# Sparse MLP of a decoder: the last pair's up product into a store without its thresholds, beside the last counts, and the multiplication in quarters

## Chip, cores and metric

One Trainium2 chip, one of its cores. The metric is the device time of one execution of the whole program in microseconds, the median of three runs. The engines are TensorE (PE), VectorE (DVE), ScalarE (ACT), GpSimd (POOL) and SyncE (SP), which issues the DMAs.

## The reference, cut to what matters

The program is a decoder of two layers on x of 16 batches x 128 rows x 1024. Six stages follow one another; the change lies in the fourth, a gated MLP that keeps half of its gate's values:

```python
x = x + _L1_attn_ref(_layernorm(x), w_gate, w_up, w_down)

def _L1_attn_ref(x, w_gate, w_up, w_down):        # I = 2752
    s = silu(einsum('bsh,ih->bsi', x, w_gate))
    k = int(0.5 * I)
    _, idx = top_k(-abs(s), k)                    # the k smallest magnitudes of each row
    s = s.at[rows, idx].set(0.0)
    s = s * einsum('bsh,ih->bsi', x, w_up)
    return einsum('bsi,hi->bsh', s, w_down)
```

## The kernel before, in words

`sparse_mlp` (L1858) works on pairs of batches, j = 0 to 7: 256 rows, in two tiles p = 0, 1 of 128 partitions. Pairs 2 to 5 run in a loop, the others are written out (`each_step_peeled`); `half` is j modulo 2, and `left` is 2 where two more pairs follow, 1 for pair 6, 0 for pair 7. Each pair has these parts:

- The **gate product** of pair j + 1 and the **up product** of pair j, one behind the other on TensorE. Each is in four steps (`STEPS`), q = 0 to 3, of seven products (a Strassen scheme) of 344 columns (`WIDE`), in PSUM banks 4 to 7 by turns. A product is 8 records in the trace. ScalarE copies the first product of a step out of its bank (`gate_p1`, `up_p1`), VectorE combines the others into four parts (`combine`, L2157, seven operations a step). TensorE may write a product when the bank of the product four ahead of it has been released (`bank_free`).
- The **threshold**: 32 counts (`COUNTS`) in a bitwise search for each row's median magnitude. For each count VectorE counts 1248 columns of both tiles (L2098) and ScalarE the other 1504 (L2367); then VectorE forms the next trial value from both. `sizes` (L2145) and `keep` (L2151) set what is below the threshold to zero.
- The **multiplication** of the kept values s with the up product. For pairs 1 to 7 it is GpSimd's `weigh` (L2033), a part at a time, while the up product runs; each part counts up `h_ready`. So the threshold must be known before the up product begins, and the up product's parts are short-lived buffers u1, t22, u3, u2. Pair 0 has no threshold by then: its up product goes whole into `first_up`, which is the memory of sT (the transposed h), and VectorE multiplies it in afterwards, one whole tile at a time (L2290).
- The **turns**: twelve groups of transposes of s on TensorE (`turn_h`, L2516), copied into sT by ScalarE (`h_taken`, L2379, L2380). The first eight (`EARLY`) run inside the up product for pairs 1 to 7, behind it for pair 0; the other four in the down product.
- The **down product** (L2545), seven products of 22 records of 512 columns, with sums of sT parts on GpSimd (`h_sums`, L2039 to L2050). VectorE (`y_add`, L2218, and L2223 to L2232) and GpSimd (`y_add`, L2056) add it to x. GpSimd's additions count up `y_added`; the first copy of the next up or gate product waits for it.
- All weights come through a ring of seven slots, loaded by SP in the order of use; SP also stores pair j - 1 behind the eighth load of pair j's up product.

The counts of pair j + 1 are spread: in the loop 23 (`COUNTS_EARLY`) lie in pair j's up and down product and nine in the gate product of pair j + 2. For pair 7 there is no gate product of a pair 8, so in pair 6's body (left = 1) all 32 run. Nine of them stand between the last combinations of the down product and VectorE's last `y_add`:

```python
counts = iter(range(COUNTS_BEHIND_FIRST if first else COUNTS_EARLY if left == 2 else COUNTS if left else 0))
...
some_next(2)
y_sixth(j)
some_next(COUNTS)
y_add(j, D3, 0, 1).then_inc(y_taken, 1)
```

In pair 7's body the threshold is applied between two combinations of the first up step (`not left and q == 0`). Behind the stage, `autocorrelation` begins with a barrier of all engines.

Of the kernel before, what the change touches and what calls it, by code (L numbers as in the profile page):

```python
# [6 lines left out]
ALU = mybir.AluOpType  # L7
# [1769 lines left out]
I = 2752  # L1777
# [55 lines left out]
EARLY = 8  # L1833
# [24 lines left out]
def sparse_mlp(nc, carry, x_in, x_out, w_gu, w_sums, w_down, w_down_sums):  # L1858
# [5 lines left out]
    with ExitStack() as ctx:  # L1864
# [70 lines left out]
        with nc.Block() as block:  # L1935
# [78 lines left out]
            def _(pool):  # L2014
# [51 lines left out]
                def body(j, half, left):  # L2066
                    if not is_first(j):
                        for q in range(STEPS):
                            weigh(j, half, q)
# [11 lines left out]
            def _(v):  # L2081
# [118 lines left out]
                def first_up_step(q, between):  # L2200
                    outs = [first_up[:, p, b * WIDE:(b + 1) * WIDE]
                            for p, b in ((0, 2 * q), (1, 2 * q + 1), (1, 2 * q), (0, 2 * q + 1))]
                    step(0, q, outs, up_first, up_full, up_taken, between)
# [38 lines left out]
                def body(j, half, left):  # L2242
                    first, second = is_first(j), isinstance(j, int) and j == 1
                    done = 0 if first else COUNTS_BEHIND_FIRST if second else COUNTS_EARLY if left else COUNTS
# [7 lines left out]
                    if first:  # L2252
# [3 lines left out]
                        for q in range(STEPS):  # L2256
                            first_up_step(q, lambda at: some(1))
# [4 lines left out]
                    elif left:  # L2262
                        apply = [lambda: sizes(half, 0), lambda: keep(half, 0), lambda: sizes(half, 1), lambda: keep(half, 1)]
                        late = iter([*range(done + 1, COUNTS), *apply])
# [10 lines left out]
                        some(1)  # L2275
                        v.wait_ge(y_added, 4 * j)
                        for q in range(STEPS):
                            gate_step(j + 1, 1 - half, q, next_late)
# [8 lines left out]
                    if first:  # L2287
                        for p in range(2):
                            part = s[:, 2 * half + p, :]
                            nc.vector.tensor_tensor(part, part, first_up[:, p, 0:I], ALU.mult)  # L2290
                        v.drain().then_inc(h_ready, 4 * STEPS)
                    counts = iter(range(COUNTS_BEHIND_FIRST if first else COUNTS_EARLY if left == 2 else COUNTS if left else 0))
# [7 lines left out]
                    if not first:  # L2300
                        for q in range(STEPS):
                            weighed(j, q)
                            if not left and q == 0:
                                threshold()
                                sizes(half, 0)
                                keep(half, 0)
                                sizes(half, 1)
                                v.wait_ge(y_added, 4 * j)
                                up_step(j, q, lambda at: keep(half, 1) if at == 0 else None)
                            else:  # L2310
                                up_step(j, q, lambda at: some_next(1))
# [23 lines left out]
            def _(act):  # L2335
# [15 lines left out]
                def up_p1(j, q):  # L2351
# [1064 lines left out]
```

## Time and profile before

| | us |
|---|---|
| three runs | 4442.09, 4445.93, 4455.78; median 4445.93 |
| profiled execution | 4457.43 |
| its span | 4455.6 |
| TensorE busy | 4082.1 (92%) |
| VectorE busy | 2882.5 (65%) |
| ScalarE busy | 1845.8 (41%) |
| GpSimd busy | 815.8 (18%) |
| matmuls of gate and up product, L2466 | 1063.6 in 3584 records |
| matmuls of the down product, L2545 | 533.7 in 1232 records |

Busy times are those of the whole span and say nothing of one stretch. The timeline of an engine gives for each group of instructions the start, the time from the first start to the last end, the engine, line and operation, the tiles, the count and, in brackets, how long the engine was idle before it and which instruction of which engine ended that.

### The profile page before, as it was taken

How to read it: one execution, taken by the hardware profiler on the slowest of the kernel's cores; microseconds unless marked ns; L12 is line 12 of the kernel's file. 1: busy time of each engine (PE TensorE's matmuls, PEld its weight loads, DVE VectorE, ACT ScalarE, POOL GpSimd, SP SyncE). 2: the span in 40 equal slices, each digit the busy share in tenths (PEclk: the TensorE clock that was granted, in tenths of full speed). 3: DMA queues.
4: the chain of work that ended last, by engine and by line, in shares of the span. 5: the costliest groups of instructions: out<-in, count | busy, mean ns of one | idle time of the engine just before them, and what ended most of it. 6: DMA issues, size and time to landing. Idle time of an engine off the chain costs nothing. (4 is left out here: it accounts for less than half of the span.)

```text
span 4455.6 us, 60319 instructions
## 1 busy us (share of the span) xinstructions
PE 4082.1 (92%) x19106; PEld 2320.1 (52%) x19106; DVE 2882.5 (65%) x6268; ACT 1845.8 (41%) x3555; POOL 815.8 (18%) x636
## 2 busy tenths in 40 slices
PE   8999999898987999988688999999999987899899
PEld 4555554565664555455345565555656443444454
DVE  4555454566565544428888988888888834888532
ACT  3333343455554111016566655555565611333100
POOL 0000000211111455520111121203021220100243
PEclk9999999899998899999899999999999988999999
DMA  3001010322222233487477888888989776444221
GB/s 141 29 28 42 28 38 27 112 92 88 87 97 84 98 158 158 185 311 259 165 278 236 314 295 312 291 309 284 330 282 315 275 238 221 153 132 141 89 100 66
DMA packets 206054, 767.54 MB, mean 172 GB/s; under 512 B 22641, under 2 KB 40434, under 8 KB 203762
## 3 DMA queue, kind: packets, MB, share of 16 engines
q1 hardware_dynamic: 205810, 764.41, 49.4%
q8 instruction: 138, 2.26, 0.2%
q14 instruction: 106, 0.87, 0.1%
HBM read 654.75 MB, written 84.41 MB: 166 GB/s over the span
## 5 line engine op out<-in xcount | busy, mean ns | idle before, releaser
L2466 PE MATMUL g_ps<-g_ring,g_xT 128*128 128x344 f32 x3584 | 1063.6, 458 | 91.3 <-ACT g_u L2355 37.6
L2466 PEld LDWEIGHTS g_ps<-g_ring,g_xT 128*128 128x128 f32 x3584 | 685.8, 192 | 460.2 <-ACT g_u L2355 38.7
L2545 PE MATMUL g_ps<-g_ring,g_sT 128*128 128x512 f32 (+1 forms) x1232 | 533.7, 593 | 4.6 <-ACTq L2381 3.0
L2367 ACT ACTIVATE g_spare_act<-g_high,g_small 128x1504 bf16<-128x1504 uint16 x256 | 394.3, 1541 | 311.8 <-DVE g_small L2125 193.3
L2367 ACT ACTIVATE g_spare_act<-g_low,g_small 128x1504 bf16<-128x1504 uint16 x256 | 394.2, 1541 | 167.2 <-DVE g_small L2125 153.5
L2545 PEld LDWEIGHTS g_ps<-g_ring,g_sT 128*128 128x128 f32 (+1 forms) x1232 | 232.3, 190 | 293.7 <-issue 290.4
L2098 DVE TENSOR_SCALAR_CACHE_REDUCE g_spare<-g_low,g_small 128x1248 uint16<-128x1248 uint16 x256 | 376.5, 1508 | 8.6 <-issue 4.9
L2098 DVE TENSOR_SCALAR_CACHE_REDUCE g_spare<-g_high,g_small 128x1248 uint16<-128x1248 uint16 x256 | 376.3, 1507 | 2.3 <-issue 1.1
L624 PE MATMUL a_ps<-a_wqkv,a_xT 128*128 128x512 f32 x768 | 339.0, 595 | 0.0
L560 ACT ACTIVATE a_probs<-a_ps,a_nmax 128x128 f32<-128x128 f32 x512 | 180.8, 365 | 215.3 <-DVE a_nmax L469 207.0
L2157 DVE TENSOR_TENSOR g_u<-g_u,g_ps 128x344 f32<-128x344 f32 x276 | 138.3, 510 | 160.4 <-PE g_ps L2466 127.7
L624 PEld LDWEIGHTS a_ps<-a_wqkv,a_xT 128*128 128x128 f32 x768 | 143.3, 191 | 162.7 <-issue 162.7
L665 PE MATMUL a_ps<-a_wo,a_oT 128*128 128x512 f32 x512 | 226.5, 595 | 0.8 <-ACTq L590 0.8
L1709 PE MATMUL m_ps<-k_wa,m_xT 128*128 128x512 f32 x448 | 199.4, 606 | 5.5 <-DVE m_h L1544 3.5
L2033 POOL TENSOR_TENSOR g_s<-g_s,g_u 128x344 f32<-128x344 f32 x84 | 79.4, 946 | 674.2 <-DVE g_u L2157 674.2
L466 DVE TENSOR_REDUCE a_nmax<-a_ps 128x4 f32<-128x512 f32 x128 | 88.0, 687 | 176.7 <-PE a_ps L636 172.1
L3250 PE MATMUL r_ps<-k_wbase,r_xT 128*128 128x512 f32 x448 | 200.5, 594 | 1.3 <-issue 1.0
L948 DVE TENSOR_REDUCE w_nmax<-w_ps 128x4 f32<-128x316 f32 x256 | 112.4, 480 | 133.0 <-PE w_ps L1169 124.6
L1709 PE MATMUL m_ps<-m_wb,m_hT 128*128 128x512 f32 x448 | 196.6, 594 | 1.5 <-ACT m_hT L1630 0.8
L1089 ACT ACTIVATE w_pT<-w_ps 79x512 f32<-79x512 f32 x256 | 138.4, 587 | 68.5 <-PE w_ps L1180 61.0
L1180 PE MATMUL w_ps<-k_ident,w_sc 128*79 128x128 f32 x1024 | 146.7, 288 | 18.6 <-ACT w_pT L1089 18.6
L665 PEld LDWEIGHTS a_ps<-a_wo,a_oT 128*128 128x128 f32 x512 | 94.8, 190 | 111.1 <-issue 107.6
(299 smaller groups left out, 6085.9 us busy)
## 6 DMA issues: line engine op xcount, KB each, us to landing
g_ring<-w_sums SPq DMA_DIRECT2D x256, 688.0 KB, 4.9
g_ring<-in_w_gu SPq DMA_DIRECT2D x192, 688.0 KB, 4.9
g_ring<-w_down_sums SPq DMA_DIRECT2D x160, 512.0 KB, 4.6
g_ring<-in_w_down SPq DMA_DIRECT2D x120, 512.0 KB, 4.5
x<-k_xr SPq DMA_DIRECT2D x80, 512.0 KB, 2.9
k_xn<-x SPq DMA_DIRECT2D x80, 512.0 KB, 5.4
k_xr<-x SPq DMA_DIRECT2D x64, 512.0 KB, 6.0
m_blocks<-in_w_gu SPq DMA_DIRECT2D x16, 1376.0 KB, 9.0
```

What stands on the lines that cost most here:

```text
L560: done = nc.scalar.activation(probs[:, h, g, r, :], PS[:, bank, r * P:(r + 1) * P], ACT.Exp, bias=nmax[:, h, g, r:r + 1], scale=HD ** -0.5 ...
L624: done = nc.tensor.matmul(PS[:, bank, :], xT[:, slot, c, :], wqkv[:, c, i * BANK:(i + 1) * BANK], start=(c == 0), stop=(c == DC - 1))
L665: done = nc.tensor.matmul(PS[:, bank, :], oT[:, slot, c, :], wo[:, c, half * BANK:(half + 1) * BANK], start=(c == 0), stop=(c == DC - 1))
L1089: nc.scalar.activation(pT[0:NK, odd, g, :], PS[0:NK, 4 + g % 2, :], ACT.Exp).then_inc(pT_ready, 1)
L1180: done = nc.tensor.transpose(PS[0:NK, 4 + g % 2, i * P:(i + 1) * P], sc[:, odd, g, i, :], ident[:, :])
L1709: last = nc.tensor.matmul(PS[:, bank, :], a[:, of, c, :], w[:, by, c, :], start=(c == 0), stop=(c == HC - 1))
L2098: nc.vector.tensor_scalar(spare[:, p, :], keys[:, p, 0:DVE_COLS], trial[:, p:p + 1], None, ALU.is_ge, ALU.add, accum_out=counted[:, p:p + 1])
L2157: nc.vector.tensor_tensor(out, sums, PS[:, bank_of(q, k), 0:WIDE], ALU.add).then_inc(taken, 1)
L2367: nc.scalar.activation(spare_act[:, p, :], keys[:, p, DVE_COLS:I], ACT.Sign, scale=-1.0, bias=trial[:, p:p + 1], accum_out=signs[:, p:p + 1])
L2466: last = nc.tensor.matmul(PS[:, bank, 0:WIDE], xT[:, half, a, c, :], ring[:, slot, c * WIDE:(c + 1) * WIDE], start=(c == 0), stop=(c == HC ...
L2545: last = nc.tensor.matmul(PS[:, DOWN_BANK[k], :], sT[0:q, DOWN_PRODUCTS[k][0], c + h, :], ring[0:q, slot, h * BANK:(h + 1) * BANK], start= ...
L3250: last = nc.tensor.matmul(PS[:, bank, :], xT[:, odd, of, c, :], wb[:, by, c, :], start=(c == 0), stop=(c == HC - 1 and k not in R_RAISED))
```

## The change

- Pair 6's body runs 23 counts for pair 7, like the loop's bodies, on VectorE and ScalarE.
- Pair 7's up product no longer uses `up_step` and `weigh`. It runs as pair 0's does, with `whole_up_step` (the former `first_up_step`, now with j) into the store `first_up`, and in the twelve places between its combinations stand the last nine counts, then `sizes` and `keep` of both tiles (the thirteenth item behind the product). Since the store is sT's memory, VectorE first waits for the end of pair 6's down product.
- For pairs 0 and 7 VectorE multiplies in quarters of 688 columns, tile by tile, and gives `h_ready` after each quarter, where pair 0 had two multiplications of 2752 columns and one signal. The early turns of both pairs wait for one quarter more than they read, since their copies overwrite the store.
- ScalarE and TensorE run pair 7's eight early turns behind the up product, as for pair 0.

```diff
@@ -2064,7 +2064,7 @@
                 def body(j, half, left):
-                    if not is_first(j):
+                    if left and not is_first(j):
                         for q in range(STEPS):
                             weigh(j, half, q)
                     h_sums(j, False)
@@ -2197,10 +2197,10 @@
-                def first_up_step(q, between):
+                def whole_up_step(j, q, between):
                     outs = [first_up[:, p, b * WIDE:(b + 1) * WIDE]
                             for p, b in ((0, 2 * q), (1, 2 * q + 1), (1, 2 * q), (0, 2 * q + 1))]
-                    step(0, q, outs, up_first, up_full, up_taken, between)
+                    step(j, q, outs, up_first, up_full, up_taken, between)
@@ -2241,7 +2241,7 @@
-                    done = 0 if first else COUNTS_BEHIND_FIRST if second else COUNTS_EARLY if left else COUNTS
+                    done = 0 if first else COUNTS_BEHIND_FIRST if second else COUNTS_EARLY
@@ -2254,14 +2254,14 @@
-                            first_up_step(q, lambda at: some(1))
+                            whole_up_step(0, q, lambda at: some(1))
                     elif second:
                         ...
-                    elif left:
+                    else:
                         apply = [lambda: sizes(half, 0), lambda: keep(half, 0), lambda: sizes(half, 1), lambda: keep(half, 1)]
-                        late = iter([*range(done + 1, COUNTS), *apply])
+                        late = iter([*range(done + 1 if left else done, COUNTS), *apply])
@@ -2272,10 +2272,16 @@
-                        some(1)
+                        if left:
+                            some(1)
                         v.wait_ge(y_added, 4 * j)
+                        if not left:
+                            v.wait_ge(down_read, READS * j)
                         for q in range(STEPS):
-                            gate_step(j + 1, 1 - half, q, next_late)
+                            if left:
+                                gate_step(j + 1, 1 - half, q, next_late)
+                            else:
+                                whole_up_step(j, q, next_late)
                         for _ in range(COUNTS):
                             next_late(None)
@@ -2284,12 +2290,15 @@
-                    if first:
-                        for p in range(2):
-                            part = s[:, 2 * half + p, :]
-                            nc.vector.tensor_tensor(part, part, first_up[:, p, 0:I], ALU.mult)
-                        v.drain().then_inc(h_ready, 4 * STEPS)
-                    counts = iter(range(COUNTS_BEHIND_FIRST if first else COUNTS_EARLY if left == 2 else COUNTS if left else 0))
+                    if first or not left:
+                        for q in range(STEPS):
+                            for p in range(2):
+                                n = slice(2 * q * WIDE, 2 * (q + 1) * WIDE)
+                                part = s[:, 2 * half + p, n]
+                                nc.vector.tensor_tensor(part, part, first_up[:, p, n], ALU.mult)
+                            v.drain().then_inc(h_ready, 4)
+
+                    counts = iter(range(COUNTS_BEHIND_FIRST if first else COUNTS_EARLY if left else 0))
@@ -2297,18 +2306,10 @@
-                    if not first:
+                    if left and not first:
                         for q in range(STEPS):
                             weighed(j, q)
-                            if not left and q == 0:
-                                threshold()
-                                sizes(half, 0)
-                                keep(half, 0)
-                                sizes(half, 1)
-                                v.wait_ge(y_added, 4 * j)
-                                up_step(j, q, lambda at: keep(half, 1) if at == 0 else None)
-                            else:
-                                up_step(j, q, lambda at: some_next(1))
+                            up_step(j, q, lambda at: some_next(1))
@@ -2405,27 +2406,27 @@
-                    if first:
+                    if first or not left:
                         for q in range(STEPS):
-                            up_p1(j, q)
+                            if q == 0 and not left:
+                                act.wait_ge(y_added, 4 * j)
+                            up_p1(j, q, False)
                             some(3)
                     some(COUNTS)
 
-                    counts = iter(range(COUNTS_BEHIND_FIRST if first else COUNTS_EARLY if left == 2 else COUNTS if left else 0))
+                    counts = iter(range(COUNTS_BEHIND_FIRST if first else COUNTS_EARLY if left else 0))
                     ...
-                    if first:
+                    if first or not left:
                         for n in range(EARLY):
                             h_taken(j, n)
@@ -2497,16 +2498,17 @@
-                        if m % NP == P5 and not is_first(j):
+                        if m % NP == P5 and left and not is_first(j):
                             for n in TURN_IN_UP.get(m // NP, ()):
-                                turn_h(j, half, n)
+                                turn_h(j, half, n, False)
 
-                def turn_h(j, half, n):
+                def turn_h(j, half, n, whole):
                     ...
-                    pe.wait_ge(h_ready, 4 * STEPS * j + 4 * (STEPS if n >= EARLY else q + 1))
+                    needed = STEPS if n >= EARLY else min(q + 2, STEPS) if whole else q + 1
+                    pe.wait_ge(h_ready, 4 * STEPS * j + 4 * needed)
@@ -2524,9 +2526,9 @@
-                    if is_first(j):
+                    if is_first(j) or not left:
                         for n in range(EARLY):
-                            turn_h(j, half, n)
+                            turn_h(j, half, n, True)
```

## Rows read from the trace of the kernel before

**Rows 1.** The page's first line.

```profile
span 4455.6 us, 60319 instructions
```

**Rows 2.** Timeline of TensorE, end of pair 6 and pair 7 (columns as told above).

```profile
3544.22 9.42 PE L2466 MATMUL g_ps<-g_ring,g_xT 128*128 128x344 f32 x32
3583.08 4.85 PE L2466 MATMUL g_ps<-g_ring,g_xT 128*128 128x344 f32 x8 [29.44 <-ACT g_u L2355]
3589.94 18.15 PE L2466 MATMUL g_ps<-g_ring,g_xT 128*128 128x344 f32 x56 [2.01 <-DVE g_u L2157]
...
3608.80 16.36 PE L2466 MATMUL g_ps<-g_ring,g_xT 128*128 128x344 f32 x56
...
3648.22 9.61 PE L2545 MATMUL g_ps<-g_ring,g_sT 128*128 128x512 f32 x22
...
3659.20 56.83 PE L2545 MATMUL g_ps<-g_ring,g_sT 128*128 128x512 f32 x132
```

**Rows 3.** Busy time by stretch, then granted clock, DMA share, GB/s.

```profile
3560.00:3570.00 10.00, 0.00 (x0) 0.00 (x0) 8.98 (x21) 7.95 (x12) 0.00 (x0) 0.50 0.00 0
```

**Rows 4.** Timeline of VectorE, end of pair 6.

```profile
3545.48 1.51 DVE L2098 TENSOR_SCALAR_CACHE_REDUCE g_spare<-g_low,g_small 128x1248 uint16<-128x1248 uint16 x1
...
3549.33 1.51 DVE L2098 TENSOR_SCALAR_CACHE_REDUCE g_spare<-g_low,g_small 128x1248 uint16<-128x1248 uint16 x1
...
3580.46 0.69 DVE L2218 TENSOR_TENSOR k_xr<-k_xr,g_ps 128x512 f32<-128x512 f32 x1
```

**Rows 5.** Timelines of ScalarE and of GpSimd in the same stretch.

```profile
3582.57 0.46 ACT L2355 ACTIVATE g_u<-g_ps 128x344 f32<-128x344 f32 x1 [3.17 <-POOL k_xr L2056]
...
3547.10 1.27 POOL L2056 TENSOR_TENSOR k_xr<-k_xr,g_u 128x512 f32<-128x512 f32 x1 [0.19 <-issue]
```

**Rows 6.** Timeline of VectorE in pair 6's body, gate product.

```profile
3351.71 0.51 DVE L2157 TENSOR_TENSOR g_u<-g_u,g_ps 128x344 f32<-128x344 f32 x1 [0.19 <-issue]
...
3366.03 0.51 DVE L2157 TENSOR_TENSOR g_s<-g_u,g_ps 128x344 f32<-128x344 f32 x1
...
3393.85 1.59 DVE L2145 TENSOR_SCALAR g_high<-g_s 128x2752 uint32<-128x2752 uint32 x1
...
3406.96 3.08 DVE L2151 SCALAR_TENSOR_TENSOR g_s<-g_high,g_thr,g_s 128x2752 f32<-128x2752 f32 x1
```

**Rows 7.** Timeline of TensorE, up product of pair 0.

```profile
2087.34 60.72 PE L2466 MATMUL g_ps<-g_ring,g_xT 128*128 128x344 f32 x200 [5.36 <-DVE g_s L2157]
```

**Rows 8.** Timeline of TensorE, gate product in pair 6's body.

```profile
3351.34 14.15 PE L2466 MATMUL g_ps<-g_ring,g_xT 128*128 128x344 f32 x48 [0.95 <-ACT g_u L2344]
3366.60 53.76 PE L2466 MATMUL g_ps<-g_ring,g_xT 128*128 128x344 f32 x185 [1.12 <-DVE g_s L2157]
```

**Rows 9.** Timelines of VectorE, TensorE and ScalarE, pair 0's multiplication and after.

```profile
2182.79 5.96 DVE L2290 TENSOR_TENSOR g_s<-g_s,g_sT 128x2752 f32<-128x2752 f32 x2
...
2188.83 4.95 PE L2516 MATMUL g_ps<-k_ident,g_s 128*128 128x128 f32 x30 [40.77 <-DVEq L2291]
2195.75 9.71 PE L2545 MATMUL g_ps<-g_ring,g_sT 128*128 128x512 f32 x22 [1.97 <-ACTq L2381]
...
2288.92 67.56 PE L2466 MATMUL g_ps<-g_ring,g_xT 128*128 128x344 f32 x224 [13.31 <-ACT g_u L2344]
...
2189.98 0.60 ACT L2380 ACTIVATE g_sT<-g_ps 128x512 f32<-128x512 f32 x1 [17.83 <-PE g_ps L2516]
```

**Rows 10.** Waits of VectorE from 2190 to 2290: total, times, longest.

```profile
DVE g_small L2123 <- ACTq L2369: 2.4, 2, 1.2
...
DVE k_xr L2218 <- PE g_ps L2545: 1.9, 2, 1.0
DVE g_u L2223 <- PE g_ps L2545: 1.1, 1, 1.1
```

**Rows 11.** Timeline of all engines, beginning of pair 0's down product.

```profile
2194.38 3.16 POOL L2039 TENSOR_TENSOR g_sT<-g_sT 128x1408 f32<-128x1408 f32 x1 [219.12 <-ACTq L2381]
2195.01 0.08 DVE L2098 DVE_READ_ACCUMULATOR g_spare<-g_high,g_small 128x1 f32 x1
2195.01 2.56 DVE L2117 TENSOR_SCALAR g_small<-g_small 128x2 f32<-128x2 f32 x1
```

More of the change, by code:

```diff
@@ L2349, in down_p1, with up_p1 @@
                     nc.scalar.activation(y1, PS[:, DOWN_BANK[D1], :], ACT.Copy).then_inc(y_first, 1)
-                def up_p1(j, q):
-                    if q >= 2 and not is_first(j):
+                def up_p1(j, q, weighed):
+                    if q >= 2 and weighed:
                         act.wait_ge(h_ready, 4 * STEPS * j + 4 * (q - 1))
@@ L2391, in body @@
                     first, second = is_first(j), isinstance(j, int) and j == 1
-                    done = 0 if first else COUNTS_BEHIND_FIRST if second else COUNTS_EARLY if left else COUNTS
+                    done = 0 if first else COUNTS_BEHIND_FIRST if second else COUNTS_EARLY
                     counts = iter(range(done, COUNTS))
@@ L2425, in body @@
                         for q in range(STEPS):
-                            if q == 0 and not left:
-                                act.wait_ge(y_added, 4 * j)
-                            up_p1(j, q)
+                            up_p1(j, q, True)
                             some_next(COUNTS_IN_UP - 1)
@@ L2551, in body @@
                                 for m in range(EARLY, len(TURNS)):
-                                    turn_h(j, half, m)
+                                    turn_h(j, half, m, False)
                             if k == X_AT_DOWN and left == 2:
```

## The prediction

> **What bounds the kernel now.** I read four views in this order: the page for the span, TensorE's timeline of the sparse MLP for its gaps, the timelines of VectorE, ScalarE and GpSimd for what ends each gap, and the waits by engine. The profiled execution has a span of 4455.6 us [rows 1]; its own time is 4457.43 us, 1.8 us more, and that is 11.5 us above the median of the runs (4445.93). I sum against the profiled execution and take the difference off the median.
>
> In the last pair (index 7), the weighed down product of pair 6 ends and TensorE runs four products of pair 7's up product from 3544.22 to 3553.64. Then it stands for 29.44 us until ScalarE has copied the first product out of its bank, and after the next one for another 2.01 us [rows 2]. During the gap the granted clock is 0.50, that is 1.2 GHz [rows 3]. The 8 records behind the gap take 4.85 us, where at the pace of 56 records in 16.36 us they take 2.34; the next 56 take 18.15, not 16.36 [rows 2]. So the gap also costs 2.51 + 1.79 = 4.3 us of clock. The whole loss is 29.44 + 2.01 + 4.3 = 35.7 us.
>
> What ends the gap: ScalarE's copy waits for y_added, which GpSimd gives when it has added the last part of pair 6's output; that waits for VectorE's last addition (L2218). VectorE reaches it only at 3580.46, because nine counts for pair 7 stand ahead of it, from 3545.48 on; one count takes 3549.33 - 3545.48 = 3.85 us, nine 34.7 [rows 4, 5]. The last down product was done by 3544.22 [rows 2]. So VectorE's counts, not data, hold the stretch.
>
> **The last pair, part by part.** (a) Pair 6's body now takes 23 counts of pair 7, not 32, on both engines. VectorE's last addition moves to 3545.5 and ends at 3546.2. GpSimd still adds two other parts in that moment, the second from 3547.10, 1.27 us each [rows 5], then the last: y_added is complete at about 3549.9. ScalarE's copy of product 1 follows at 3550.4, before TensorE wants the bank back at 3553.64. Gap gone.
>
> (b) The nine counts go into the twelve places between the combinations of pair 7's up product, three a step. Nothing is saved on VectorE: it is a question of cover. A step with three counts took VectorE from 3351.71 to 3366.54 in pair 6's gate product, 14.8 us [rows 6]; TensorE needs 16.36 us for the seven products of a step [rows 2]. The latest bank is released 22.8 us after the start of a step's first product (7.0 for three products, then 14.8 and, my estimate, 1 of hand-over), and the product that takes it over starts at 23.4 (ten products at 2.34): 0.6 us to spare. Two bounds: the whole up product of pair 0, built the same way, ran 200 records in one piece at 60.72 us, 2.43 us a product with its slow start in it [rows 7]; pair 6's gate product with counts lost 0.95 and 1.12 us at its start, where VectorE came late from a count [rows 8]. Pair 7 has no count ahead of it, so I take no stall, with 0 to 2.1 us (and 1 us more a step if the 0.6 doesn't hold) for the range. The up product then ends at 3544.22 + 4 x 16.36 = 3609.7.
>
> (c) The thresholds. The first sizes fits behind the first two combinations of the last step (3601.3), keep behind the fourth; with 1.59 us for a sizes, 3.08 for a keep [rows 6] and 0.51 for each combination I get: keep 0 to 3609.1, sizes 1 to 3611.3, last combination to 3611.9, keep 1 to 3615.0. This is T.
>
> (d) The multiplication leaves GpSimd (16 multiplications beside TensorE) and comes to VectorE, exposed. Two whole parts took 5.96 us in pair 0, 2.98 each [rows 9]; a combination of 344 columns takes 0.51 [rows 6]. A line through both gives 0.16 us + 1.03 ns a column, so 0.86 us for 688 columns, and eight make 6.9 us. The bounds are 5.96 (nothing fixed) and 7.7 (eight drains of 0.1 besides); I take 6.9, a quarter in 1.72. The Trainium skill (VectorE: DVE Perf Modes, section The TRN2 errata) says that an operation on SBUF pays a fixed latency once per instruction, so that small tiles pay it each time, which speaks against quarters; its table entry of 58 cycles plus the columns would give an estimate of 0.78 us a piece and 6.2 in all, 0.7 less than the rows' line.
>
> (e) The turns. With whole stores, turns 0 and 1 wait for two quarters (T + 3.4), 2 to 5 for three (T + 5.2), 6 and 7 for all (T + 6.9). In pair 0 of before they began when both parts were multiplied, 2188.83, ScalarE's first copy began at 2189.98, and the down product at 2195.75: 6.92 us from first turn to down product, set by eight copies in a row on ScalarE [rows 9]. Begun at T + 3.4 the chain is through at T + 10.3; the last quarter (T + 6.9, then two turns and two copies, 2.4 us) is 1 us ahead of that. So the down product begins at 3615.0 + 10.3 = 3625.3, where it began at 3648.22 [rows 2]: **22.9 us**. If nothing overlapped it were T + 6.9 + 6.92 = 3628.8: 19.4. If the clock were up for the turns, about 1 us better: 24. The down product itself, to 3716.03, and what is behind it keep their length. Late turns, sums on GpSimd and the ring loads run beside it as before.
>
> (f) Queues. SP stores pair 6 behind the eighth up load: it waits there for GpSimd's last addition, now 3549.9. The next load could go when the second product is done (3548.9), so it is 1 us late, with some 14 us before its product is due (3562.9). The loads of the up product come without the pause; the steady stages have the same pace. Cost 0, some 2 us if the ring ran dry.
>
> **Pair 0.** Only quarters and earlier turns change. T0 = 2182.79. Before, the down product began at T0 + 12.96; by (d) and (e) it begins at T0 + 10.3: 2.6 us earlier. But VectorE bounds what follows: TensorE stands 13.31 us at the next gate product for a copy behind VectorE's last addition [rows 9]. So what counts is what VectorE gets: it finishes the multiplication 0.9 us later, and in the down product it waited 1.1 + 1.9 us for TensorE and 2.4 for ScalarE [rows 10], of which the first 1.2 was for ScalarE's copies. 3.0 + 1.2 - 0.9 = 3.3, capped by TensorE's own 2.6. I take **2.5 us**, bounds -1 and +4.
>
> One row speaks on the lower bound. A small VectorE operation (L2117) took 2.56 us while GpSimd's first sum (L2039, 3.16 us) ran [rows 11]. GpSimd's sum comes some 2.6 us earlier now, beside the two operations of begin. The Trainium skill (SBUF — State Buffer, section Who interferes with whom) states that a two-port VectorE operation and a GpSimd one take the shared pair as an exclusive lock, the other being blocked; the 2.56 agrees. By that rule the loss moves from one operation to another of the same stretch, with at most 0.6 us more (3.16 against 2.56).
>
> **Sum.** 22.9 + 2.5 = 25.4 us. The profiled execution would take 4457.43 - 25.4 = 4432.0, the median 4445.93 - 25.4 = **4420.5 us**.
>
> **Rivals.**
> 1. The counts don't hide: the 0.6 us of (b) is used up by ScalarE's copy, which stands behind three counts, and TensorE waits 1 to 2 us in each of four steps. For: small slack. Against: pair 0's up product. Price 4 to 8 us: 4424 to 4429. Chance 0.12.
> 2. The tail doesn't overlap: turns and copies run behind the last quarter. For: ScalarE takes the copies one by one. Price 3.6 us in pair 7, 2.6 in pair 0: 4427. Chance 0.12.
> 3. The change doesn't do what it says: something else than the counts holds pair 7's first copy, such as y_added or the ring, and the gap stays, while (d) and (e) are added behind it. Then the multiplication's exposed tail (about 15 us from the end of the up product) meets the removed counts' 34.7 only in part: gain under 13, 4433 to 4446. For: SP and GpSimd are close to each other at 3550. Against: each has its work done by then in the rows. Chance 0.06.
> 4. The other side, slower: TensorE stands from 3609.7 to T + 3.4 = 3618.4, runs 30 short transposes with pauses, and the clock stays at 1.2 GHz in the down product. Each matmul then costs 0.86 in place of 0.43 (56.83 us for 132 records, [rows 2]). It takes 25.4 / 0.43 = 59 slow records of 154 to eat the gain, and all 154 give 66 us: 4487. Against: behind the 29.44 us gap only some 8 records were fully slow [rows 2]. Chance 0.03.
> The forecast keeps 0.67.
>
> **Chances and range.** A measurement of this kernel can tell about 0.3%, 13.3 us, from no change. Forecast and rivals 1 and 2 are all faster by more; rival 3 is mostly within: faster 0.90, same 0.07, slower 0.03. The bounds of the forecast itself: last pair 19.4 to 24.4, pair 0 from -1 to 4, so 4418 to 4428; with rivals 1 and 2, and 4 us of scatter of a median of three (runs 4442.09 to 4455.78) toward each side, 4412 to 4432.
>
> **What would show it.** Right: no gap behind pair 7's fourth up product; the up product in about 65.5 us with counts beside it; VectorE's eight short multiplications in about 7 us; a gap of some 15 us with transposes in it ahead of the down product, which begins about 81 us after the up product; pair 0's down product 10 us after keep. Wrong: waits between up products for VectorE or ScalarE (rival 1), a tail over 19 us (rival 2), a granted clock of 0.5 well into the down product (rival 4), or the gate product of pair 2 not earlier by 2 us against pair 0's keep.

## The result, and the profile after

The changed kernel takes 4431.74 us (median of eleven runs, 4423.1 to 4435.71). The kernel before, run eleven times beside it, takes 4455.19 (4442.09 to 4460.9); its first three runs, the ones shown ahead of the prediction, had given 4445.93. The ratio is 0.9948 with an interval of 0.9939 to 0.9957, which is 23.2 us (19 to 27) of 4455.19. The forecast was 25.4 us and 4420.5 us: the gain comes within about 2 us of it, the time is 11.2 us above it.

The first two lines of the page of the changed kernel, beside [rows 1]:

```profile
span 4426.5 us, 60323 instructions
...
PE 4077.6 (92%) x19106; PEld 2318.2 (52%) x19106; DVE 2888.0 (65%) x6282; ACT 1845.5 (42%) x3555; POOL 797.7 (18%) x620
```

GpSimd runs 16 operations fewer (620, 636 before), the multiplications of pair 7; VectorE runs 14 more. TensorE's busy time falls by only 4.5 us: what went was idle time.

The span is 29.1 us shorter, more than the stage gave. I split it by three marks of TensorE's timeline: the first matmul of the stage's first gate product, the first of pair 7's up product (called S below), and the last of pair 7's down product. The first to the last is the **stage length**. Before: 1933.40 to 3716.03, 1782.63 us; after: 1927.81 to 3685.63, 1757.82. So the stage gave 24.81 us. Ahead of it lie another 5.6 us, in code that the change leaves alone, and behind it 1.3 us were lost. The last section comes back to those.

TensorE's timeline after, pair 0's tail and pair 7, beside [rows 2, 9]:

```profile
2180.98 6.13 PE L2518 MATMUL g_ps<-k_ident,g_s 128*128 128x128 f32 x30 [38.28 <-DVEq L2299]
2188.11 9.71 PE L2547 MATMUL g_ps<-g_ring,g_sT 128*128 128x512 f32 x22 [1.00 <-ACTq L2382]
...
2280.98 67.19 PE L2467 MATMUL g_ps<-g_ring,g_xT 128*128 128x344 f32 x224 [13.00 <-ACT g_u L2345]
...
3536.83 64.94 PE L2467 MATMUL g_ps<-g_ring,g_xT 128*128 128x344 f32 x224
3610.43 6.49 PE L2518 MATMUL g_ps<-k_ident,g_s 128*128 128x128 f32 x30 [8.66 <-DVEq L2299]
3617.72 9.71 PE L2547 MATMUL g_ps<-g_ring,g_sT 128*128 128x512 f32 x22 [0.80 <-ACTq L2382]
...
3628.80 56.83 PE L2547 MATMUL g_ps<-g_ring,g_sT 128*128 128x512 f32 x132
```

Pair 7's up product is now one piece, 224 records in 64.94 us, where [rows 2] shows the first 152 in four pieces, with 29.44 us behind the first and 2.01 us behind the second; turns stood between the later ones. What is new is the 8.66 us in front of the turns. S is 3536.83; the down product begins at S + 80.89 (before S + 104.00), and its 132 records take the same 56.83 us as before. From S to the end of the down product it was 171.81 us and is 148.80: **23.0 us**. Of pair 0: the down product begins 2.05 us sooner after the stage's start (260.30, 262.35 before), the next gate product 2.35 us sooner (353.17, 355.52). From there to S 0.25 us are lost again: 23.0 + 2.05 - 0.25 = 24.8.

VectorE's timeline after, the multiplication of pair 0 and pair 7 from its last addition for pair 6:

```profile
2177.46 6.99 DVE L2298 TENSOR_TENSOR g_s<-g_s,g_sT 128x688 f32<-128x688 f32 x8
...
3538.42 0.68 DVE L2218 TENSOR_TENSOR k_xr<-k_xr,g_ps 128x512 f32<-128x512 f32 x1
3544.07 0.51 DVE L2157 TENSOR_TENSOR g_u<-g_u,g_ps 128x344 f32<-128x344 f32 x1 [4.97 <-PE g_ps L2467]
...
3603.75 3.08 DVE L2151 SCALAR_TENSOR_TENSOR g_s<-g_high,g_thr,g_s 128x2752 f32<-128x2752 f32 x1
3606.91 7.00 DVE L2298 TENSOR_TENSOR g_s<-g_s,g_sT 128x688 f32<-128x688 f32 x8
```

GpSimd's and ScalarE's rows in the same places:

```profile
2186.74 3.95 POOL L2039 TENSOR_TENSOR g_sT<-g_sT 128x1408 f32<-128x1408 f32 x1 [217.07 <-ACTq L2382]
...
3541.50 1.27 POOL L2056 TENSOR_TENSOR k_xr<-k_xr,g_u 128x512 f32<-128x512 f32 x1 [0.19 <-issue]
3542.81 0.46 ACT L2356 ACTIVATE g_u<-g_ps 128x344 f32<-128x344 f32 x1 [6.37 <-POOL k_xr L2056]
```

VectorE's last addition for pair 6 stands at 3538.42 (S + 1.6) in place of 3580.46, GpSimd's last one ends at 3542.77, and ScalarE copies the first product out of its bank at S + 6.0, before TensorE asks for the bank again (S + 9.4). VectorE is done with `keep` at 3606.83, 5.1 us behind the end of the up product, and multiplies in eight pieces in 7.00 us.

Stretches of TensorE during the turns of pair 7 (busy time of PE, its weight loads, DVE, ACT and POOL; then the granted clock, DMA share and GB/s):

```profile
3612.00:3614.00 2.00, 2.00 (x11) 1.79 (x10) 1.79 (x3) 1.37 (x3) 0.00 (x0) 0.50 0.00 0
3614.00:3616.00 2.00, 2.00 (x11) 1.98 (x10) 0.00 (x0) 1.58 (x5) 0.00 (x0) 0.50 0.00 0
3616.00:3618.00 2.00, 1.21 (x7) 0.97 (x6) 0.00 (x0) 1.30 (x3) 1.80 (x1) 0.87 0.04 8
```

Nearly all of the 30 turns run at 1.2 GHz (granted clock 0.50): 6.49 us. In pair 0 of the kernel before they took 4.95 [rows 9]; there they began at 1.2 GHz too, but the clock was up before they were through:

```profile
2188.00:2190.00 2.00, 1.17 (x6) 1.17 (x7) 1.87 (x2) 0.02 (x1) 0.00 (x0) 0.50 0.00 0
...
2192.00:2193.00 1.00, 1.00 (x12) 1.00 (x10) 0.86 (x1) 0.89 (x2) 0.00 (x0) 1.00 0.00 0
```

The down product behind them is at 2.4 GHz in both.

### The profile page after: what moved, and what is told of

It is laid out like the page before. It is cut to its first block and busy times, and to the rows that moved or that the text cites. A ratio compares the mean times of both kernels' runs of the same rounds, so it can differ in the third digit from the quotient of the medians.

```text
span 4426.5 us, 60323 instructions
## 1 busy us (share of the span) xinstructions
PE 4077.6 (92%) x19106; PEld 2318.2 (52%) x19106; DVE 2888.0 (65%) x6282; ACT 1845.5 (42%) x3555; POOL 797.7 (18%) x620
## 5 line engine op out<-in xcount | busy, mean ns | idle before, releaser
L2033 POOL TENSOR_TENSOR g_s<-g_s,g_u 128x344 f32<-128x344 f32 x72 | 65.7, 913 | 634.5 <-DVE g_u L2157 634.5
```

## The experiments

All stand against the same kernel before. "Stage" is the stage length of the profiled execution, which repeated within 1 us in the changed kernel and the two variants of it that should not differ from it in time (1757.82, 1758.81, 1758.72), while whole executions scatter by some 20 us. It repeats less well where the 29.44 us gap remains: from S to the end of the down product the kernel before took 171.81 us, e2 and e13, which leave pair 7 alone, 170.47 and 173.15. The first 56 records behind the short wait took 18.15, 16.46 and 19.51 us there, so most of it is clock. So a gain in the stage is known only to 1 or 2 us.

Over whole executions the ratio to the kernel before is 0.9948 for the changed kernel, 0.9938 for e1, 0.9941 (0.9925 to 0.9958) for e3, 0.9948 for e7 and e8, 0.9944 for e9, 0.9947 for e10 and 0.9932 (0.9920 to 0.9945) for e11. They don't tell these variants apart (only e12, at 0.9906, stands clear of the changed kernel); what is said of differences between them rests on one trace each.

### Each half of the change alone: e1, e2

e1 is the changed kernel with pair 0's multiplication put back; e2 is the kernel before with quarters and earlier turns in pair 0 only.

```diff
-                    if first or not left:
+                    if first:
+                        for p in range(2):
+                            ...
+                    if not left:
                         for q in range(STEPS):
```

> The changed kernel, but pair 0's multiplication is again one operation of 2752 columns per tile with one signal behind both, as before. Theory (the gain is the nine counts put beside pair 7's up product, less the exposed tail): 22.9 us faster than before, ratio 0.9949, pair 0 as before (down product 12.96 us behind keep). Rival (pair 0's quarters bring a good part): well under 20 us. Rival (nothing of it comes through to the end): within 5 us of before.

> The kernel before, with only pair 0's multiplication in quarters and its early turns begun behind two of them. Theory: the down product of pair 0 begins 2.3 us earlier and everything up to pair 1 is moved by as much: 2.3 us faster, ratio 0.9995, below what the rounds can tell; the trace shows it as the time from keep to the next gate product's restart. Rival (VectorE, which bounds that stretch, loses the 1.0 us that the quarters cost it): 0 to 1 us slower.

e1: stage 1760.13, 22.5 us under the kernel before; ratio 0.9938 (0.9918 to 0.9958). e2: stage 1780.75, 1.9 us under it; ratio 0.9988 (0.9976 to 1.0000). Together 24.4 of 24.8, and pair 7 carries nine tenths, but that they add up so well is in part luck. Of e2's 1.9 us only 0.54 come up to S; the other 1.34 fall in pair 7, where e2 changes nothing. At its next gate product pair 0 is 2.33 us ahead in e2 and 2.35 in the changed kernel; at S, over the six traces with the same pair 0 (changed kernel, e2, e4 to e7), 0.5 to 1.9 are left. Which part of the pairs between takes the rest is not worked out here.

### Quarters or whole tiles: e3

The changed kernel with two multiplications of 2752 columns and one signal in both pairs.

> The changed kernel, but both pairs multiply a whole tile at a time (2 operations of 2752 columns in place of 8 of 688, one signal). Theory: VectorE is done 1.0 us sooner (5.96 in place of 7.0), but turn and copy chain (6.9 us) starts only then: down product 12.9 us behind the last keep in place of 10.7, so pair 7 loses 2.2 us and pair 0 2.3: 18 to 21 us faster than before. Rival (fixed cost per operation eats the overlap): as fast as the changed kernel or 1 us faster.

Pair 7 in the timelines of TensorE and of VectorE:

```profile
3618.61 5.43 PE L2516 MATMUL g_ps<-k_ident,g_s 128*128 128x128 f32 x30 [11.19 <-DVEq L2297]
3625.68 4.56 PE L2545 MATMUL g_ps<-g_ring,g_sT 128*128 128x512 f32 x10 [1.64 <-ACTq L2380]
```

```profile
3612.57 5.96 DVE L2296 TENSOR_TENSOR g_s<-g_s,g_sT 128x2752 f32<-128x2752 f32 x2
```

The multiplication itself is 1.0 us shorter (5.96 against 7.00), and still the down product begins 2.38 us later in pair 7 (S + 83.27) and 2.69 later in pair 0 (262.99); stage 1763.64, 5.8 us longer. By the trace, eight pieces cost 1.0 us of VectorE and buy 3.4 us of overlap in pair 7, 3.7 in pair 0. Whole executions don't show it: e3's ratio is 0.9941, no slower than the changed kernel's 0.9948.

### The counts left where they were: e4

All of the change, but pair 6's body runs 32 counts as before, and pair 7 begins with its threshold ready.

```diff
-done = 0 if first else COUNTS_BEHIND_FIRST if second else COUNTS_EARLY
+done = 0 if first else COUNTS_BEHIND_FIRST if second else COUNTS_EARLY if left else COUNTS
```

> The changed kernel, but all 32 counts of pair 7 stay in pair 6's body, as before; its up product still goes whole into the store, with sizes and keep between its first combinations, and the multiplication in quarters follows. This isolates the counts' move. Theory: the gap of 29 us behind four up products is back with 4 us of slow clock, and the tail behind the up product (quarters, turns, copies) is added: about 0.5 + 10.7 us, in which only keep is missing. So 11 us slower than before, less 2.3 of pair 0: 8 to 9 us slower, ratio 1.002. Rival (the store and not the counts bring the gain): faster than before.

```profile
3536.00 9.42 PE L2468 MATMUL g_ps<-g_ring,g_xT 128*128 128x344 f32 x32
3575.16 57.24 PE L2468 MATMUL g_ps<-g_ring,g_xT 128*128 128x344 f32 x192 [29.73 <-ACT g_u L2357]
3636.38 5.06 PE L2519 MATMUL g_ps<-k_ident,g_s 128*128 128x128 f32 x30 [3.99 <-DVEq L2300]
3643.37 9.71 PE L2548 MATMUL g_ps<-g_ring,g_sT 128*128 128x512 f32 x22 [1.93 <-ACTq L2383]
```

The gap is back, 29.73 us for ScalarE's copy, so it is the place of the nine counts that made it. The ratio is 0.9999 (0.9987 to 1.0012), the stage 1784.24, only 1.6 us over the kernel before; that is the miss of this run. Pair 7 is 3.4 us longer (down product at S + 107.37), pair 0 2.1 shorter. I had left out that the old up product had the thirty turns in it (about 3.3 us) and the stall of 2.01 us behind the first `keep`. Without them, and with the clock up sooner behind the gap (192 records in 57.24 us, where 56 in 16.36 would make 56.1), it is 7.8 us shorter (96.40 against 104.16), which pays for most of the tail of 10.97 us. So for pair 7 the store alone is worth less than nothing; what it does is to give the counts a place.

### How much cover the counts have: e5, e6

The changed kernel with idle VectorE work in the first place of three of the four steps of pair 7's up product: one addition of 344 columns (e5), three of 1248 (e6).

> The changed kernel with one more VectorE operation of 344 columns (0.5 us, adding a scratch buffer to itself, its result unused) in each of the first three steps of pair 7's up product. Theory: VectorE waits 1.1 to 1.7 us a step for TensorE there, and the bank released last has 0.6 us to spare: no stall, the up product stays at 64.9 us in one piece. Rival 1 of the prediction (no slack): about 0.5 us a step longer, 66.4.

> The same with three operations of 1248 columns (some 4.4 us) in each of the first three steps. Theory: cover is gone; VectorE's step of 14.8 becomes 19.2 us against TensorE's 16.2, so TensorE waits some 3.8 us in the first step and 3 in each of the next two: the up product takes 73 to 75 us and the down product starts 8 to 10 us later. If VectorE had more cover than I see (banks released early), under 3 us longer.

Up product of e5 in TensorE's timeline, and TensorE's waits in that of e6 (us in total, times, longest):

```profile
3541.58 64.94 PE L2480 MATMUL g_ps<-g_ring,g_xT 128*128 128x344 f32 x224
```

```profile
PE g_ps L2480 <- DVE g_sT L2157: 6.6, 6, 2.0
PE g_ps L2480 <- DVE g_u L2157: 1.2, 3, 0.8
```

e5 costs nothing (64.94 again). In e6 the nine additions take 1.459 us each, 13.1 in all, and the up product 75.15: 10.2 us appear, 2.9 are swallowed, so a step has about 1 us of cover beyond its three counts. I had written 0.6 in the prediction, and its theory of the cover stands. Each was one execution, judged by the stage's marks.

### TensorE kept busy ahead of the turns: e7

56 transposes into a spare bank between up product and turns of pair 7, output unused.

> The changed kernel with 56 transposes of no use (into a bank that nobody reads) on TensorE between pair 7's up product and its first turn. They hold the granted clock up in the gap. Theory: the 30 early turns took 6.49 us at 0.50, and they would take less at 1.00; but their copies on ScalarE, 0.65 to 0.7 us each, then set the chain: the down product begins 1 us sooner, 24 us faster than before. If the clock alone made the tail long: 3 us. If the chain were set by the last quarter only: 0.

```profile
3588.84 6.28 PE L2532 MATMUL g_ps<-k_ident,g_xT 128*128 128x128 f32 x56
3597.66 1.09 PE L2518 MATMUL g_ps<-k_ident,g_s 128*128 128x128 f32 x8 [2.54 <-DVEq L2299]
3599.44 4.15 PE L2518 MATMUL g_ps<-k_ident,g_s 128*128 128x128 f32 x22 [0.69 <-DVEq L2299]
3604.80 7.56 PE L2551 MATMUL g_ps<-g_ring,g_sT 128*128 128x512 f32 x17 [1.22 <-ACTq L2382]
```

```profile
3596.00:3598.00 2.00, 0.34 (x3) 0.34 (x4) 1.88 (x3) 0.00 (x0) 0.00 (x0) 1.00 0.00 0
...
3600.00:3602.00 2.00, 2.00 (x11) 1.99 (x10) 1.13 (x2) 1.15 (x2) 0.00 (x0) 0.50 0.00 0
```

The first eight turns ran at 2.4 GHz (1.09 us), then the clock fell to 0.50 inside the turns all the same. The down product begins at S + 80.73 (80.89 without): nothing gained. So this run doesn't settle what turns at full clock throughout would be worth; it shows that eight turns at 2.4 GHz are worth nothing, as the other 22 wait for VectorE's third quarter (they begin at S + 75.4).

### One pass in place of two: e8, e9, e10

`keep` (3.08 us a tile) and the multiplication (3.5) both run through s on VectorE, exposed. Here GpSimd multiplies the store with the unmasked s (not yet cut by the threshold) while the up product runs, and VectorE's one pass per quarter takes that product where the magnitude reaches the threshold. e8 does so in pairs 0 and 7, e9 in 7 alone, e10 in 0 alone.

```diff
-part = s[:, 2 * half + p, n]
-nc.vector.tensor_tensor(part, part, first_up[:, p, n], ALU.mult)
+nc.vector.scalar_tensor_tensor(s[:, 2 * half + p, n], size, thr[:, p, :].bitcast(F32),
+                               first_up[:, p, n], ALU.is_ge, ALU.mult)
```

> A version meant to be faster than both, for pairs 0 and 7: GpSimd multiplies the up product's parts in the store with the gate's values while the up product runs (it doesn't need the threshold for that), and keep then masks the product in quarters: one VectorE operation per quarter and tile does keep and multiplication. sizes of the second tile go into the buffer of the low keys. Theory: VectorE's tail loses two keeps (6.2 us) in pair 0, which bounds there; in pair 7 three quarters of keep lie beside the last products, and the down product begins some 8 us earlier, about 72.5 us behind the up product's start in place of 80.9. In all 12 to 15 us faster than the changed kernel, ratio to before 0.991 to 0.992. Rival: GpSimd's multiplications hold VectorE's operations with two inputs in memory up, 1 to 3 us each, and half of it is lost.

VectorE and GpSimd of e8, in pair 7:

```profile
3605.53 0.92 DVE L2176 SCALAR_TENSOR_TENSOR g_s<-g_low,g_thr,g_sT 128x688 f32<-128x688 f32 x1
...
3607.16 1.53 POOL L2071 TENSOR_TENSOR g_sT<-g_sT,g_s 128x344 f32<-128x344 f32 x1 [2.28 <-DVE g_sT L2183]
3607.85 1.58 DVE L2176 SCALAR_TENSOR_TENSOR g_s<-g_low,g_thr,g_sT 128x688 f32<-128x688 f32 x1
```

A quarter of one tile costs 0.92 us alone and 1.58 beside GpSimd. Pair 0's down product comes 6.06 us sooner than in the changed kernel (254.24), pair 7's 5.11 (S + 75.78): 11.2 us. The expectation was S + 72.5 and 12 to 15 us in all. The stage is 2.9 us shorter (1754.97): 8.3 us went between pair 0's down product and S, where nothing is edited. The pair in which the loop branches back takes 217.5 us there, 211.0 in the changed kernel (from the first transposes of one pair to those of the next). The next two tell whether the work in pair 0 or that in pair 7 does it.

> The masked version for pair 7 alone; pair 0 multiplies in quarters as in the changed kernel. In the run with both, the down product of pair 7 began 5.1 us sooner (75.8 us behind the up product's start in place of 80.9) and pair 0's 6.1 us sooner, but the pairs between took 8.3 us longer, most of it in the pair at the loop's branch (217.5 us in place of 211 to 212.5). Theory (that loss comes with this execution's DMA wait at the branch and has nothing to do with the masked product): here the pair at the branch takes 211 to 212.5 us and the stage is 5 us shorter than the changed kernel's 1757.8, so 1753. Rival (the masked pair 7 lengthens the loop): 217 again, stage 1758.

> The masked version for pair 0 alone; pair 7 as in the changed kernel. Theory as above: pair 0's down product begins 6 us sooner and the stage is 6 us shorter, 1752. Rival (pair 0's earlier end, or its additions on GpSimd, make the pair at the branch 5 us longer): 217 us there again, and the stage as in the changed kernel.

e9: stage 1751.04, 6.8 us under the changed kernel, branch pair 210.97. e10: 1756.42, 1.4 under it, branch pair 216.17. So the loss comes with e10's edit, in a place that it doesn't touch.

### Copies shared, and empty instructions: e11, e12, e13

e11 is e8 with VectorE taking three of ScalarE's eight copies in pair 7's tail.

> The masked version for both pairs, and in pair 7 the eight early turns go into eight banks, so that TensorE doesn't wait for copies, and VectorE, which is idle by then, copies three of them (turns 3, 5 and 7). Tells what sets the start of the down product behind the last quarter (3.6 us from the last keep to the down product). Theory: the copies in a row on ScalarE (0.65 us each, five in a row behind the third quarter) set it: 1.5 to 2 us sooner than 75.8. Rival: TensorE's transposes at 1.2 GHz set it, no more than 0.5 us sooner. It also is a second execution of the masked version for both: if the loop's 217 us come back here, they belong to the version.

```profile
3595.21 1.71 PE L2565 MATMUL g_ps<-k_ident,g_s 128*128 128x128 f32 x8 [2.37 <-DVEq L2179]
3598.24 4.61 PE L2565 MATMUL g_ps<-k_ident,g_s 128*128 128x128 f32 x22 [1.32 <-DVEq L2179]
3603.66 2.84 PE L2594 MATMUL g_ps<-g_ring,g_sT 128*128 128x512 f32 x6 [0.81 <-DVEq L2329]
```

The down product begins at S + 75.76, e8's was 75.78: sharing gave nothing. From the third quarter (3598.24) to the down product it is 5.42 us. In e8 it was 5.37, with 22 turns in 4.33 us and ScalarE's last copies in a row; in e11 the turns take 4.61 and the copies wait for them. In e9, with ScalarE alone and turns as slow (4.62), it was 5.51. So the turns on TensorE and the copies on ScalarE are nearly equally long, and relieving one of them gives 0.1 us. The branch pair is 216.02 again.

What goes with the long pair in all fifteen traces is where VectorE's loop begins, counted in the instructions of its own compiled program: at number 2558 (before, e1, e3), 2567 (changed kernel, e2, e4 to e7, e9) or 2563 (e8, e10, e11). GpSimd's loop begins later in e8, e10 and e11 too, by the 16 multiplications of pair 0, so VectorE's program has to be moved alone. e12 is e11 and four empty instructions ahead (2567); e13 is the kernel **before** and five (2563). The edit of e12:

```diff
+                for _ in range(4):
+                    v.drain()
```

> The version with masked products and shared copies, with four drains more in VectorE's program at the beginning of the sparse MLP, where it waits for data. The loop over pairs 2 to 5 then begins at VectorE's instruction 2567 in place of 2563, as in the changed kernel. Theory (the place of VectorE's loop in its instruction stream sets what has to be fetched at the branch back): VectorE's idle time behind the branch falls from 8.8 to 3.9 us and the pair there takes 211 to 212.5 us in place of 216.0: 4 to 5 us faster than without them, stage about 1747. Rival (the masked pair 0 itself, by its timing, lengthens it): 8.8 us and 216 us stay.

> The kernel before with five drains more in VectorE's program at the beginning of the sparse MLP; nothing else. Its loop begins at instruction 2563 in place of 2558. Theory: VectorE's idle time behind the branch goes from 3.99 (and 2.10 a little later) to 8.8 us, the pair there from 212.5 to 216 or 217.5 us: 4 to 5 us slower than before, stage about 1787. Rival: no change, 212.5.

VectorE's first count behind the branch back, in its timeline: before, after, e11, e12, e13.

```profile
2931.36 1.51 DVE L2098 TENSOR_SCALAR_CACHE_REDUCE g_spare<-g_low,g_small 128x1248 uint16<-128x1248 uint16 x1 [3.99 <-issue]
...
2936.49 0.16 DVE L2120 SCALAR_TENSOR_TENSOR g_small<-g_small 128x2 f32<-128x2 f32 x1 [2.10 <-issue]
```

```profile
2923.67 1.51 DVE L2098 TENSOR_SCALAR_CACHE_REDUCE g_spare<-g_low,g_small 128x1248 uint16<-128x1248 uint16 x1 [3.87 <-issue]
```

```profile
2916.00 1.51 DVE L2108 TENSOR_SCALAR_CACHE_REDUCE g_spare<-g_low,g_small 128x1248 uint16<-128x1248 uint16 x1 [8.83 <-issue]
```

```profile
2923.16 1.51 DVE L2108 TENSOR_SCALAR_CACHE_REDUCE g_spare<-g_low,g_small 128x1248 uint16<-128x1248 uint16 x1 [4.14 <-issue]
```

```profile
2936.69 1.51 DVE L2098 TENSOR_SCALAR_CACHE_REDUCE g_spare<-g_low,g_small 128x1248 uint16<-128x1248 uint16 x1 [8.98 <-issue]
```

At the branch VectorE stands without a wait that the profile shows, 8.98 us in e13 where the kernel before has 3.99 and 2.10. e13's branch pair takes 216.17 us (before 212.47) and its stage 1791.65, 9.0 us longer, for five instructions that do nothing. Of these, 3.7 us lie in the branch pair, 1.1 in the other pairs between, 2.9 in pair 0 (down product after 265.21, 262.35 before) and 1.3 in pair 7 (S + 105.34), where the 56 records behind the short wait took 19.51 us in place of 18.15; what makes the parts outside the branch pair is not shown. Over whole executions the ratio is 1.0005 (0.9995 to 1.0016), 7 us slower at most: so some of the 9.0 lies in this one execution, and whole executions of e13 don't show an effect of the position. Those of e12 (0.9906, against e11's 0.9932) go the way of the trace. e12 is back at 211.27 and at a stage of 1747.12, 10.7 us under the changed kernel, and is the fastest here: 4418.76 us, ratio 0.9906 (0.9892 to 0.9920).

## Why the prediction was right in the gain, and where it was wrong

By its own steps, before the measured value the predicted one:

| step | predicted | measured |
|---|---|---|
| (a) first copy of pair 7 | S + 6.2 | S + 6.0 |
| (b) up product ends | S + 65.5, no stall | S + 64.9, none |
| (c) T, end of the last `keep` | S + 70.8 | S + 70.0 |
| (d) eight quarters | 6.9 us | 7.00 |
| (e) first turn; down product | T + 3.4; T + 10.3 | T + 3.6; T + 10.9 |
| (f) queues | 0 | no wait in the up product |
| last pair | 22.9 us | 23.0 |
| pair 0 | 2.5 us | 2.05 to 2.35 |
| sum | 25.4 us | 24.8 in the stage, 23.2 in the runs |

**What failed is the base, not the gain.** The step that failed is the last of the sum, "the median 4445.93 - 25.4": it took the difference off a median of three, with "4 us of scatter of a median of three". Eleven runs give 4455.19 for the kernel before, 9.3 us above the three; and I had seen that the profiled execution stood 11.5 us above them. Taken off 4455.19 the same 25.4 give 4429.8, 1.9 from the result. The measured 4431.74 lies outside the forecast's own bounds (4418 to 4428) and 0.3 us under the end of the widened range (4432), though neither of the rivals that widened it came about. The "4 us" were too small for a kernel whose runs spread from 4442.09 to 4460.9. Counting the profiled execution (4457.43) as a fourth run would have given a base of 4450.9, half of the way.

The agreement in pair 7, 22.9 against 23.0 us, is closer than it deserves. T came 0.8 us sooner than forecast and the way from T to the down product was 0.6 longer, and the two nearly cancel; and pair 7 of the kernel before varies by more than 1 us from one execution to the next (171.81 here, 170.47 and 173.15 in e2 and e13).

**Step (d)** held to 0.1 us: the line through the rows of 2752 and of 344 columns gives 6.9, seen 7.00. The Trainium skill (VectorE: DVE Perf Modes, section The TRN2 errata) gives by its table entry an estimate of 6.2 us: 0.8 too little, and the measurement decides. Its warning that small pieces pay the fixed part each time is borne out in kind by e3 (1.0 us for eight pieces in place of two), and didn't decide, as the overlap is worth 3.4.

**Step (e)** was 0.6 us short: 0.2 up to the first turn, 0.4 from there to the down product (7.29 us against 6.92). The slow turns explain little of the 0.4. The chain of 6.92 had begun at 1.2 GHz as well, and in e1, with the same pair 7, the turns took 5.26 us, and the down product began at S + 80.80 all the same:

```profile
3598.67 5.26 PE L2523 MATMUL g_ps<-k_ident,g_s 128*128 128x128 f32 x30 [8.66 <-DVEq L2304]
3605.80 9.71 PE L2552 MATMUL g_ps<-g_ring,g_sT 128*128 128x512 f32 x22 [1.87 <-ACTq L2387]
```

It waited 1.87 us for ScalarE's last copy there, where it waits 0.80 in the changed kernel. So 1.2 us of slower turns cost 0.1 to 0.2 us, and the copies on ScalarE set most of the end, as the prediction had it. What its sum left out is that the chain is interrupted: it let the whole chain of [rows 9], in which every turn was free to go, begin at T + 3.4, though turns 2 to 5 wait for the third quarter by its own words. From the third quarter (S + 75.37 in e7, which is T + 5.4) six groups of turns and their copies took e7 5.36 us, which gives T + 10.7. That is also why e7's eight turns at 2.4 GHz gave nothing.

**Pair 0** was 0.2 to 0.4 short, for reasons that the prediction named. VectorE's waits from 2183 to 2283, beside [rows 10]:

```profile
DVE k_xr L2218 <- PE g_ps L2547: 2.2, 2, 1.2
DVE g_small L2123 <- ACTq L2370: 1.5, 2, 1.3
DVE g_u L2223 <- PE g_ps L2547: 1.1, 1, 1.1
```

Of the 3.0 us of waits for TensorE nothing went (1.1 + 2.2 now), as the down product came sooner too; for ScalarE 0.9 of 2.4 went. The row of GpSimd's first sum shows 3.95 us where [rows 11] has 3.16 (and 3.15 in pair 7 of the changed kernel, where VectorE has nothing to do), and VectorE's small operation is no longer the one held up. The Trainium skill (SBUF — State Buffer, section Who interferes with whom) has it that the shared pair is a lock which the later of the two has to wait for; that the loss went over to GpSimd agrees with it.

**The rivals.** Rival 1 (counts don't hide) fell with the up product in one piece, and e5 and e6 put its border at about 1 us a step more. Rival 2 (no overlap) fell in the changed kernel; e3, in which nothing overlaps, prices it at 2.4 and 2.7 us with the shorter multiplication (3.6 and 2.6 in the prediction). Rival 3 (something else than the counts holds the gap) fell with e4, where the counts alone bring it back. Rival 4 (clock low in the down product) fell: 132 records in the same 56.83 us.

## What to carry to other kernels

When a peeled last iteration has lost the work that its filler was meant to lie beside, look for what the fillers now stand in front of: nine counts of 3.85 us held one addition of 0.69, and it was the place that cost, not the work. Price a move by the chain in the stage (marks in the trace repeated to 1 us here, and to 3 us where a gap let the clock fall) and the end time by many runs of the whole, of which the profiled one is one. A multiplication exposed in a tail was cheaper here, by the trace, in pieces that let the next engine start than in fewer and faster ones.

## What the runs showed of the hardware that was not expected

**A branch back costs by where the loop lies.** VectorE stood 3.99 + 2.10, 8.8 to 9.0 or 3.8 to 4.1 us at the same branch, with its loop at its instruction 2558, 2563 or 2567, in all fifteen traces, and e12 and e13 move it between these with empty instructions alone. The pair there took 212.5 us in the three traces with 2558, 216.0 to 217.5 at 2563, and 211.0 to 212.3 at 2567, so only 2563 stands clearly apart in the time. That the position decides is shown; what the engine does in the time is not. The Trainium skill (Runtime: NRT & Kernel Launch, section Instruction fetch mechanics) says that a taken branch whose target is not among the instructions held makes the engine fetch before it goes on; the idle time without a releaser agrees with that, and no run here shows the fetch, nor why 2563 and 2567 differ.

**Whole executions differ by up to 20 us in stages that no kernel edited.** A stretch of 50 us ahead of the stage, in the kernel before and in e7 (columns as above; the granted clock is the third number from the end):

```profile
1446.00:1496.00 50.00, 42.87 (x123) 24.60 (x124) 31.49 (x51) 5.74 (x11) 25.61 (x12) 0.75 0.45 170
```

```profile
1446.00:1496.00 50.00, 46.22 (x157) 24.26 (x157) 32.45 (x70) 6.49 (x14) 35.44 (x18) 0.97 0.48 181
```

123 matmuls against 157 in the same time, at 0.75 and 0.97. The stage began anywhere from 1913.6 to 1933.4 us in fifteen traces, 20 us in code that is the same in all; the kernel before has the latest start. The 5.6 us ahead of the stage are a difference of this kind, and not a gain of the change. It may be what stood between the profiled execution and the median of three as well (11.5 us); the runs without a trace can't show that.
